# Stacking of queries and keys by 0/1 pattern matmuls, the last norm in two pairs of blocks, and transposed rows taken some blocks further on

### What is the reference?

```python
# x: (1, 1024, 128), ctx: (1, 6404, 128), all float32
qkv = x @ qkv_w + qkv_b                       # 16 heads of 8
attn = softmax(q @ k.T / sqrt(8)) @ v
x = layernorm(x + attn @ proj_w + proj_b)
x = layernorm(x + (gelu(x @ ctx.T) * (x @ ctx.T)) @ ctx)
scores = softmax(x @ gate_w.T)                # 8 experts in 4 groups
# 2 groups by their best score, then 2 experts within them, weights summed to 1
x = layernorm(x + sum_e combine[:, e] * (silu(gate_e(x)) * up_e(x)) @ w2_e.T)
```

### Which lines change?

- Queries and keys are projected once, 4 float32 matmuls of 128x512 (three ahead of everything, one in the prologue). ScalarE rounds each to fp32r (`parts_hi`) and VectorE makes the rest from the same bank (`parts_lo`); for the fourth, GpSimd does both.
- A build is now two fp32r matmuls of 32 rows, with 0/1 patterns as weights, into one bank; ScalarE copies the bank straight to the stack. The splits on GpSimd and VectorE, the spread weights and the spread biases are gone. The four masked copies of the keys for the first unit go from ScalarE to GpSimd.
- The tables are set anew: 8 context chunks in the prologue, one in the steps with 9 builds, and four (`TAIL_CONTEXTS`) between the last steps, where VectorE takes them. GpSimd splits some chunks during the cross part, and TensorE waits for them chunk by chunk.
- In the cross part the norm of the second half is applied two blocks later and its rows are transposed three blocks later; the steps of the first half's next norm and of the router go one or two blocks further on.
- The last norm and its store go in two pairs of blocks.

```diff
-FIRST_BUILDS = 3
+PROJECTIONS = ((1, 0), (0, 0), (1, 1), (0, 1))
+FIRST_PROJECTIONS = 3
+FIRST_BUILDS = 2
+FIRST_TILES = FIRST_PROJECTIONS + FIRST_BUILDS
 BUILDS = 4 * NG
-FULLS = 4
 SPLIT_AT = UT + 2
-WIDE_WARM_UP, FIRST_FILL = 4, 4
+WIDE_WARM_UP, FIRST_FILL = 4, (0, 2)
 
 
 TURN, PROJECT, ATTEND, X1 = 57, 58, 59, 62
@@ -94,16 +96,15 @@
     return 0, b - 3 * NG, 1
 
 
-def builds_by_pool(b):
-
-    return b - 1
-
-
-PROLOGUE = {0: ("build", 3), 2: ("build", 4), 4: ("build", 5), 6: ("values", 0), 8: ("context", 0), 9: ("values", 1),
-            11: ("context", 1), 12: ("build", 6), 13: ("context", 2), 15: ("build", 7), 17: ("build", 8), 19: ("build", 9)}
-IN_STEPS = {0: ("build", 10), 1: ("context", 3), 3: ("context", 4), 4: ("context", 5), 5: ("context", 6), 9: ("build", 11),
-            11: ("context", 7), 12: ("context", 8), 13: ("build", 12), 14: ("context", 9), 17: ("context", 10),
-            19: ("build", 13), 20: ("context", 11), 21: ("context", 12), 25: ("build", 14), 29: ("build", 15)}
+PROLOGUE = {0: ("project", 3), 1: ("build", 2), 2: ("values", 0), 4: ("context", 0), 5: ("build", 3), 6: ("context", 1),
+            8: ("context", 2), 9: ("build", 4), 10: ("context", 3), 12: ("context", 4), 13: ("build", 5), 14: ("context", 5),
+            16: ("values", 1), 17: ("context", 6), 18: ("build", 6), 19: ("context", 7)}
+IN_STEPS = {0: ("context", 8), 2: ("build", 7), 4: ("build", 8), 6: ("build", 9), 9: ("build", 10), 12: ("build", 11), 17: ("build", 12),
+            20: ("build", 13), 25: ("build", 14), 28: ("build", 15)}
+TAIL_CONTEXTS = {55: 9, 60: 10, 61: 11, 63: 12}
+FIRST_TAIL = min(TAIL_CONTEXTS.values())
+LATE_COLUMNS = {15: 10, 23: 11, 27: 12}
+LATE_ROWS = {19: 9, 31: 10, 35: 11, 39: 12}
...
-        ident_rep = sb("ident_rep", [P, H, 4, D], f32, values_only)
+        patterns = sb("patterns", [P, 4, GH, 4, D], f32r, values_only)
...
+        parts_hi = sb("parts_hi", [P, 4, HALF], f32r, builds_only)
+        parts_lo = sb("parts_lo", [P, 4, HALF], f32r, builds_only)
+        full = sb("full", [P, HALF], f32, builds_only)
         wqkv = sb("wqkv", [P, 3 * C], f32, builds_only)
-        w_rep = sb("w_rep", [P, 2, H, 4, D], f32, builds_only)
...
-            for th in range(2):
-                sp.wait_ge(normed, th + 5)
-                sp.dma_start(out_view[:, HB * th:HB * (th + 1), :], x_rows[:, HB * th:HB * (th + 1), :]).then_inc(stored, 16)
-            sp.wait_ge(stored, 32)
+            for n, part in enumerate((slice(0, HB), slice(HB, HB + 2), slice(HB + 2, TB))):
+                sp.wait_ge(normed, n + 5)
+                sp.dma_start(out_view[:, part, :], x_rows[:, part, :]).then_inc(stored, 16)
+            sp.wait_ge(stored, 48)
...
+            nc.gpsimd.tensor_copy(full[:, 0:2 * P].rearrange("p (n c) -> p n c", c=P),
+                                  ident[:, :].unsqueeze(1).broadcast_to([P, 2, P])).then_inc(warm_set, 1)
+            nc.gpsimd.memset(patterns[:, :, :, :, :].bitcast(f32), 0.0).then_inc(patterns_clear, 1)
...
-            def part_stack(b):
-
-                w, g, th = build_of(b)
-                pool.wait_ge(score_done, build_tile(b) + 1)
-                if b == 2:
-                    pool.wait_ge(rows_marked, 1)
-                link(nc.gpsimd.tensor_scalar(high_p[:, :], full[:, b % FULLS, :], low_rows_of[:, w:w + 1], 1.0,
-                                             ALU.mult, ALU.mult))
-                nc.gpsimd.tensor_tensor((q_st, k_st)[w][:, g, halves[th]], full[:, b % FULLS, :], high_p[:, :].bitcast(f32),
-                                        ALU.subtract).then_inc(built_p, 1)
-                pool.wait_ge(built_p, builds_by_pool(b))
-
-            def root(n):
+            def head_keys(kh):
+
+                pool.wait_ge(rows_marked, 2)
+                pool.wait_ge(score_done, build_tile(2 * kh) + 1)
+                for hh in (2, 3, 0, 1):
+                    nc.gpsimd.tensor_scalar(k_head[:, hh, halves[kh]], k_st[:, 0, halves[kh]].bitcast(f32), head_rows[:, hh:hh + 1], 1.0,
+                                            ALU.mult, ALU.mult).then_inc(k_head_set, 1)
+
+            def part_last():
+
+                pool.wait_ge(score_done, project_tile(3) + 1)
+                nc.gpsimd.tensor_copy(parts_hi[:, 3, :], full[:, :]).then_inc(late_high, 1)
+                pool.wait_ge(late_high, 1)
+                nc.gpsimd.tensor_tensor(parts_lo[:, 3, :], full[:, :], parts_hi[:, 3, :].bitcast(f32), ALU.subtract).then_inc(late_low, 1)
+
+            def root(n, of=slice(0, HB)):
 
                 pool.wait_ge(spread_known, n + 1)
-                link(nc.gpsimd.tensor_scalar(norm_s[:, 0, :], mean_var[:, :, 1], EPS, 1.0, ALU.add, ALU.mult))
-                nc.gpsimd.tensor_tensor(norm_s[:, 1, :], norm_s[:, 0, :], minus_half[:, :], ALU.pow).then_inc(root_made, 1)
+                link(nc.gpsimd.tensor_scalar(norm_s[:, 0, of], mean_var[:, of, 1], EPS, 1.0, ALU.add, ALU.mult))
+                nc.gpsimd.tensor_tensor(norm_s[:, 1, of], norm_s[:, 0, of], minus_half[:, of], ALU.pow).then_inc(root_made, 1)
...
-            part_stack(2)
-            for b in (3, 4, 5):
-                part_stack(b)
+            head_keys(0)
+            head_keys(1)
+            part_last()
             pool.wait_ge(bias_v_here, 16)
             pool.wait_ge(constants_set, 4)
             bias_values(0)
-            bias_values(1)
-            part_stack(6)
-            split_max(0)
-            for b in (7, 8, 9, 10):
-                part_stack(b)
-            split_max(1)
-            part_stack(11)
             for c in (0, 1, 2):
                 split_columns(c)
-            part_stack(12)
-            split_max(2)
-            for c in (3, 4, 5, 6):
+            split_max(0)
+            bias_values(1)
+            for c in (3, 4, 5, 6, 7, 8):
                 split_columns(c)
-            part_stack(13)
-            split_max(3)
-            part_stack(14)
-            for c in (7, 8, 9, 10):
-                split_columns(c)
-            split_max(4)
-            part_stack(15)
+            split_max(1)
             pool.wait_ge(x_here[0], 16)
             pool.wait_ge(x_here[1], 16)
             pool.wait_ge(proj_here, 32)
             nc.gpsimd.tensor_tensor(pre_norm[:, :, :], x_rows[:, :, :],
                                     bias_p[:, :].unsqueeze(1).broadcast_to([P, TB, C]), ALU.add).then_inc(pre_bias, 1)
-            for c in (11, 12):
-                split_columns(c)
-            for c in (0, 1):
+            split_max(2)
+            split_max(3)
+            pool.wait_ge(score_done, build_tile(BUILDS - 1) + 1)
+            split_rows(0)
+            split_max(4)
+            for c in (1, 2, 3):
                 split_rows(c)
             split_max(5)
-            for c in range(2, 7):
+            for c in range(4, FIRST_TAIL):
                 split_rows(c)
             split_max(6)
-            for c in range(7, CTX_CHUNKS):
-                split_rows(c)
             split_max(7)
+            split_columns(FIRST_TAIL)
             root(0)
...
+                if k in LATE_COLUMNS:
+                    split_columns(LATE_COLUMNS[k])
+                if k in LATE_ROWS:
+                    split_rows(LATE_ROWS[k])
+            root(3)
+            root(4)
+            for n in range(2):
+                root(5 + n, slice(2 * n, 2 * n + 2))
...
+            def take_projection(i):
+
+                w, _ = PROJECTIONS[i]
+                bank = tile()
+                if i < FIRST_PROJECTIONS:
+                    nc.scalar.activation(parts_hi[:, i, :], bank, ACT.Identity, bias=bias_in[:, w:w + 1]).then_inc(score_done, 1)
+                else:
+                    nc.scalar.activation(full[:, :], bank, ACT.Identity, bias=bias_in[:, w:w + 1]).then_inc(score_done, 1)
+
             def take_build(b):
 
-                w, g, _ = build_of(b)
-                if b >= FULLS:
-                    if b - FULLS < 2:
-                        sc.wait_ge(built_v, b - FULLS + 1)
-                    else:
-                        sc.wait_ge(built_p, builds_by_pool(b - FULLS))
+                w, g, th = build_of(b)
                 bank = tile()
-                nc.scalar.activation(full[:, b % FULLS, :], bank, ACT.Identity, bias=bias_col[:, g, w:w + 1]).then_inc(score_done, 1)
+                if w:
+                    nc.scalar.activation(k_st[:, g, halves[th]], bank, ACT.Identity, bias=top_rows[:, 0:1]).then_inc(score_done, 1)
+                else:
+                    nc.scalar.copy(q_st[:, g, halves[th]], bank).then_inc(score_done, 1)
...
-                if t < 2 * GH:
-                    kh, hh = t // GH, (2, 3, 0, 1)[t % GH]
-                    if t == GH:
-                        sc.wait_ge(built_p, 1)
-                    nc.scalar.activation(k_head[:, hh, halves[kh]], k_st[:, 0, halves[kh]].bitcast(f32), ACT.Copy,
-                                         scale=head_rows[:, hh:hh + 1]).then_inc(k_head_set, 1)
...
+            def project_rows(i):
+
```

(179 more changed lines are left out.)

63 lines of the change are left out of this document (25 added, 38 removed).

### What does the profiler show before the change?

How to read it: one execution, slowest core, us unless ns; L and a number is a source line. 1 busy time by engine, 2 the same in 40 slices (tenths; PEclk the granted TensorE clock), 3 DMA queues, 4 the chain that set the end, 5 groups by cost and what they waited for, 6 DMA issues and landing times.

```text
span 445.4 us, 7763 instructions
## 1 busy us (share of the span) xinstructions
PE 426.7 (96%) x2915; PEld 278.0 (62%) x2915; DVE 342.8 (77%) x559; ACT 312.2 (70%) x555; POOL 162.8 (37%) x181
## 2 busy tenths in 40 slices
PE   8889999999999999999999999999999999999993
PEld 6453444444344343445878887778767868988883
DVE  4998888888999999345798777679798747678655
ACT  2647888889889898999678878868777752332230
POOL 5747026711782737012444444353344421000001
PEclk9999999999999999999999999999999999999998
DMA  8300000000000000003300200000000000000000
GB/s 270 107 1 0 3 2 1 1 0 2 1 1 1 1 1 2 0 1 96 96 1 0 96 0 3 0 1 1 0 1 1 0 1 0 2 1 1 24 1 24
DMA packets 6862, 8.37 MB, mean 19 GB/s; under 512 B 1572, under 2 KB 5160, under 8 KB 6824
## 3 DMA queue, kind: packets, MB, share of 16 engines
q1 hardware_dynamic: 6264, 7.61, 5.3%
q10 hardware_dynamic: 560, 0.26, 0.2%
HBM read 7.35 MB, written 0.52 MB: 18 GB/s over the span
## 4 chain that ended last, share of the span: by engine, by line
PE 78%; DVE 11%; ACT 5%; issue 4%; POOL 1%; POOLq 0%; DVEq 0%; ACTq 0%
PE psum L909 15%; PE psum L883 12%; PE psum L1101 6%; PE psum L999 4%; PE psum L1000 4%; PE psum L1001 4%; PE psum L1012 4%; PE psum L1013 4%; PE psum L1014 4%; PE psum L1086 3%; PE psum L1088 3%; PE psum L1087 3%; DVE neg_max L1180 3%; DVE hid L1362 2%; PE psum L798 2%
## 5 line engine op out<-in xcount | busy, mean ns | idle before, releaser
L1180 DVE TENSOR_REDUCE neg_max<-psum 128x2 f32<-128x1024 f32 x128 | 149.2, 1220 | 16.4 <-PE psum L852 15.5
L672 ACT ACTIVATE probs<-psum 128x512 f32<-128x512 f32 x224 | 118.4, 597 | 15.4 <-PE psum L883 13.4
L567 POOL TENSOR_TENSOR hid_lo<-hid,hid_hi 128x512 fp32r<-128x512 f32 (+1 forms) x51 | 66.3, 1300 | 96.4 <-ACT hid_hi L686 96.4
L1362 DVE TENSOR_TENSOR hid<-gelu,psum 128x512 f32<-128x512 f32 (+1 forms) x102 | 69.6, 684 | 32.0 <-ACT gelu L702 27.2
L909 PE MATMUL psum<-probs,v_strip 128*32 128x256 f32 x1024 | 79.9, 390 | 2.2 <-ACT o_T L658 1.7
L702 ACT ACTIVATE gelu<-psum 128x512 f32<-128x512 f32 (+1 forms) x102 | 61.2, 600 | 21.6 <-PE psum L1001 21.4
L686 ACT CAST hid_hi<-hid 128x512 fp32r<-128x512 f32 (+1 forms) x102 | 62.8, 616 | 12.0 <-DVE hid L1362 11.3
L883 PE MATMUL psum<-q_st,k_st 32*128 32x512 f32 x224 | 64.9, 495 | 0.4 <-ACT full L611 0.4
L883 PEld LDWEIGHTS psum<-q_st,k_st 32*128 32x128 f32 x224 | 29.3, 181 | 46.1 <-ACT probs L672 22.6
L852 PE MATMUL psum<-k_st,q_st 32*128 32x512 f32 x232 | 57.3, 494 | 0.7 <-DVE q_st L1170 0.5
L723 ACT ACTIVATE silu<-psum 128x512 f32<-128x512 f32 x32 | 19.0, 598 | 48.0 <-PE psum L1088 48.0
(11 more groups left out here) (164 smaller groups left out, 693.8 us busy)
## 6 DMA issues: line engine op xcount, KB each, us to landing
ctx_rows<-in_ctx SPq DMA_DIRECT2D x5, 640.0 KB, 8.7
w_rows<-in_L_ffn_w_weight SPq DMA_DIRECT2D x1, 1024.0 KB, 5.9
x_rows<-in_x SPq DMA_DIRECT2D x2, 256.0 KB, 4.1
out<-x_rows SPq DMA_DIRECT2D x2, 256.0 KB, 2.3
wqkv<-in_L_attn_qkv_w ACTq DMA_DIRECT2D x1, 192.0 KB, 3.5
bias_v<-in_L_attn_qkv_b ACTq DMA_DIRECT2D x1, 64.0 KB, 6.9
wproj<-in_L_attn_proj_w SPq DMA_DIRECT2D x1, 64.0 KB, 9.8
bias_p<-in_L_attn_proj_b SPq DMA_DIRECT2D x1, 64.0 KB, 9.8
```

The source lines that it names most:

```text
L567: nc.gpsimd.tensor_tensor(hid_lo[0:rows, k % 4, :], hid[0:rows, k % 3, :], hid_hi[0:rows, k % 4, :].bitcast(f32), ALU.subtract).then_inc(x ...
L672: nc.scalar.activation(probs[:, n % 2, hh, :], bank, ACT.Exp, scale=SCALE).then_inc(score_done, 1)
L1180: V.tensor_reduce(neg_max[:, u, kh, b, 2 * p:2 * (p + 1)], slot.rearrange("p (h k) -> p h k", h=2), axis=AX.X, op=ALU.max, negate=True).th ...
L1362: V.tensor_tensor(hid[0:rows, k % 3, :], gelu[0:rows, k % 2, :], cross_bank(k)[0:rows, :], ALU.mult).then_inc(xa_hid, 1)
```

### What were the times without the change?

| | us |
|---|---|
| median of 3 | 445.81 (445.54 to 446.62) |
| profiled execution | 447.16, span 445.4 |
| PE busy | 426.7 (96%) |
| DVE busy | 342.8 (77%) |
| ACT busy | 312.2 (70%) |
| POOL busy | 162.8 (37%) |

### What did the forecast say?

Attention steps were taken as bound by TensorE's chain, which pays in full for work between its tiles. 6.3 - 2.5 + 0.7 + 1.0 + 0.7 + 0.6 = 6.8 us less gave 439.0 us, range 436.0 to 442.5.

### Did it help?

The kernel now needs 1.1% less time.

The changed kernel took 441.09 us (median of 4, 440.89 to 441.63) against 446.16 us of the kernel before on the same chip: ratio 0.9886, 95% interval 0.9874 to 0.9899, that is 5.1 us less. The profiled execution took 441.23 us, with a span of 439.4 us and a granted clock of 0.996.

The account below looks back on a forecast made before the run.

Parts of the forecast that it names:

- The steps: Attention steps: 9 builds and one context chunk replace 6 builds and 10 chunks, 12.96 us become about 6.7, 6.3 us less.
- The four chunks in and before the last steps: Last steps, where TensorE and ScalarE take turns: four moved context chunks cost up to 0.63 us each, 2.5 us more.
- The start: Up to the first maxima tile: one more stage, but no bias matmuls and a plain copy last, 0.7 us less.
- The first step: End of the prologue: cheaper builds let the first attention step start about 1 us earlier; five moved chunks counted as nothing.
- The cross part: Later transposes remove up to 1.0 us of waiting for normalised rows, GpSimd's late splits may delay low parts: 0.7 us less.
- The end: Last norm: GpSimd's 1.01 us root and half of the 1.11 us normalising overlap with the other pair, 0.6 us less.
- The way to the other side: VectorE's maxima hold the steps' pace, moved chunks and late splits add full time: about 447.5 us; slower had chance 0.03.

### Why was the prediction right, and which of its terms were not?

The kernel became 5.1 us faster (446.16 to 441.09 us). The forecast was 439.0 us, 6.8 us less, with a range of 436.0 to 442.5 us that held the time; the direction and the main mechanism were right, but of its six terms none had quite the right size. That the sum came so near is in part luck: by the traces four terms promised 3.5 us too much, and the other two 2.2 us too little.

**Main cause.** TensorE's order of work sets the time of the attention steps: a plain step takes 2.24 us, one with a context chunk 2.89, one with a float32 build 3.30 and one with a pattern build 2.97. VectorE's row maxima (1.22 us each) set most of the prologue, so what TensorE does there is nearly free. Moving five context chunks from the steps into the prologue of the kernel before, with every float32 build and every split left in place, gave 3.2 of the 5.1 us (443.37 us against 446.53 us). In its trace the steps and the tail were 3.3 us shorter and the prologue 0.5 us longer; the rest of that execution's gain is a start 0.6 us earlier, which varies between executions. Putting the same five back into the changed kernel's steps cost 3.8 to 4.2 us. The last norm in two pairs gave 1.1 us: undivided again, the kernel took 442.52 us. Moving the last four chunks out of the steps gave 1.3 us: with them back it took 442.64 us. These three make 5.6 us; they were measured in different kernels and to some tenths, so what is left for the pattern builds is about nothing. That fits the steps' pitches: 6 float32 builds of 1.06 us are 6.4 us, and 9 pattern builds of 0.73 us are 6.6 us. A build is cheaper, but three more of them now stand where TensorE is short.

**The steps, forecast at 6.3 us less** (9 builds and 1 chunk in place of 6 builds and 10 chunks). Measured in the traces: 5.1 us. From the first exponential to the seventh `o_T` copy (ScalarE makes one for each eight steps) it fell from 151.4 to 146.7 us, and 0.4 us of the new time is the chunk that now stands at step 55. Two sizes were wrong. A pattern build costs 0.73 us, not 0.67. And a unit of eight steps without insertions has a wait of 0.4 to 0.5 us of TensorE for ScalarE's `o_T` copy, which disappears when something stands before it, so the first insertion of a unit is partly free: the two float32 builds of the fourth unit added 1.65 us (21.55 less 19.9) and not 2.1.

**The four chunks in and before the last steps, forecast at 2.5 us more.** Measured: 0.4 us for the one in the steps and 0.5 us for the three in the tail, the last eight steps. From the seventh `o_T` copy to the first gelu it took 15.55 us before, 16.05 after, and 15.55 again with the four back in earlier steps. ScalarE's exponentials of two banks, 1.02 us each and two to a step, set the tail, and TensorE had room there. Only the chunk behind the last rows showed, with a wait of 0.3 us for the tail's one bank.

**The start, forecast at 0.7 us less.** It was nothing. The first maxima came at 13.4 us in place of 14.0, but they did so too in the kernel before with only its tables changed: in both, TensorE's transposes of the input took 1.2 us in place of 1.8 (by the code, they wait for the halves of the input to land). In runs that keep the changed kernel's start they took 1.0 to 1.8 us, so this is spread between executions, and part of why the two profiled ones lie 6.0 us apart in span and the medians only 5.1. From these transposes to the first maxima it was 6.2 us before and after. The new order has one stage more, and that is likely what ate the dropped bias matmuls; no run takes the two apart.

**The first step, forecast 1.0 us earlier.** From the first maxima to the first exponential it took 23.5 us before and 23.6 after. The step of the argument that failed is not the cheaper builds but the five moved chunks, counted as nothing since VectorE sets the pace of the prologue. With these five out of it again, the changed kernel's prologue took 22.8 us, so fewer and cheaper builds gave 0.8 us and the chunks took it back. Most of that is the chunk put behind the last maxima tile, where VectorE no longer sets the pace: from the last maxima tiles to the first score tiles TensorE took 1.48 us before (one float32 build between them), 1.47 after (a pattern build and a chunk) and 0.74 with the pattern build alone.

**The cross part, forecast at 0.7 us less.** It moved by 0.1 us, but as the sum of two effects larger than forecast. Its later transposes of normalised rows were to save 1.0 us of waiting, and GpSimd's late splits of context chunks to cost 0.3. It took 159.9 us before and 159.8 us after; with the rows turned at the old blocks and the late splits kept, 161.8 us; with the rows turned late and no late splits, 158.3 us. So the later blocks gave 1.6 to 2.0 us, and GpSimd's late splits took 1.5 to 1.9 us, each pair of traces being good to some 0.3 us. The forecast named both and had both too small. The waits seen before were no bound for the first: the late splits themselves lengthen the normalising that the rows wait for. Four `TENSOR_SCALAR` instructions of 128x128 on VectorE take 1.11 us at the end of the kernel, where GpSimd is idle. In the cross part they took 2.1 us before, 3.1 us after, and 3.5 us with the old blocks and the late splits, where two of GpSimd's split instructions came behind its usual one. The Trainium skill, SBUF — State Buffer, section "SBUF: two separate sides", says that VectorE and GpSimd share one pair of ports: a VectorE instruction in a two-port mode, or one with two inputs in SBUF beside a GpSimd instruction that reads SBUF, and a GpSimd instruction shut each other out for their whole length. The traces agree: VectorE's `hid`, with one input in PSUM, took 685 ns before and 684 after, while `hid_lo`, with both inputs in SBUF, went from 692 to 753. No run tests the ports by themselves.

**The end, forecast at 0.6 us less.** Measured: 1.1 to 1.2 us, with the last norm and its store split in two pairs of blocks. The overlap of root and normalising gave 0.7 us. The rest was missed: the last store is half as large, and from the last normalising to the end it took 2.2 us in place of 2.7 us.

**The way to the other side**, that VectorE's maxima would hold the steps at the old pace, did not come. With the pattern matmuls of nine builds done twice the kernel grew by 3.3 us, so TensorE is still what sets these steps. But each pair added only 0.37 us (0.41 by the traces), while a lone pair occupies 0.63 us, so the price of an insertion is partly that of standing alone.

### What carries over to other kernels?

Before making a piece of work cheaper, ask whether it can stand where its engine waits anyway: here five chunks of transposes cost 3.3 us in the steps and 0.5 to 0.9 us in the prologue, and moving them gave more than all the new arithmetic. Ask it slot by slot: behind the last tile that the waiting engine needs, a slot is no longer free. Work that is moved to an idle-looking engine must be read together with what shares its ports: GpSimd's late splits cost the cross part 1.5 us, although GpSimd was busy for only 83.5 us of its 159.8. And when work is moved away from a place where its engine then waits, look at the granted clock of what follows, in more than a few executions.

### What did the runs show of the hardware?

- With the five chunks taken out of the changed kernel's prologue, 2 of 10 executions took 5.4 and 5.7 us longer than the median of the others. In the profile of one TensorE was busy for 4.5 of 6 us from 26 to 32 us (5.2 with the chunks), waited 0.58 us until 36.7 us, and its granted clock then was 1.00 until 38 us, 0.50 (1.2 GHz) from 39 to 51 us, across the first steps, and 1.00 again from 52 us on. Behind a wait of 0.80 us that ended at 85.1 us it was 0.50 again from 86 to 89 us. A wait of 0.61 us at the same place in the kernel with the last four chunks in its steps was followed by a clock of 1.00.
- Two fp32r matmuls of 32 rows by 512 columns start 0.23 us apart when they follow others of their kind, and 0.31 us apart when they come behind a different kind of work.
- VectorE's subtraction `hid_lo` of 128x512, with both inputs in SBUF, took 692 ns on average before and 753 ns after, while GpSimd's busy time in the cross part rose from 69.0 to 83.5 us.
